# RWKV stage of a one-core vision tower: channel mixing one step behind the attention half, row normalisation on ScalarE

## What was changed

The channel mixing of a chunk moves one step later, so that step s works on the attention half of s and on the channel mixing of s-1. The steps are peeled accordingly: the first has no channel mixing, and that of the last chunk stands behind the last step. TensorE takes all six key products before the channel keys and the gate of s-1, then the transposes of s, the first tile of channel values, the transposes of s+2, and the other four tiles. The ten normalisations of a step go from VectorE to ScalarE, as x*rs + nb; GpSimd computes nb = -mean*rs with two more small operations. On VectorE the exponents stand ahead of the statistics of s+2, and both mixes (`mix_b`, `mix_a`) behind the scan.

```diff
@@ -411,6 +411,8 @@
...
         rs2 = sb("rs2", [P, NT])
+        nb1 = sb("nb1", [P, NT])
+        nb2 = sb("nb2", [P, NT])
         xn1 = sb("xn1", [P, NT, D])
...
@@ -503,10 +505,10 @@
...
         res2 = made("res2", len(GROUPS), 2)
-        ve1 = made("ve1", 1)
-        ve2 = made("ve2", 1)
-        rs1_made = made("rs1_made", 1)
-        rs2_made = made("rs2_made", 1)
+        ve1 = made("ve1", 2)
+        ve2 = made("ve2", 2)
+        rs1_made = made("rs1_made", 2)
+        rs2_made = made("rs2_made", 2)
 
...
@@ -515,7 +517,23 @@
...
 
-            return not isinstance(step[0], int) or CHUNKS * step[0] + step[1] + k < CHUNKS * LAYERS
+            return not isinstance(step[0], int) or 0 <= CHUNKS * step[0] + step[1] + k < CHUNKS * LAYERS
+
+        def layer_of(step):
+
+            return step[0] + step[1] // CHUNKS
+
+        def out_bank(s, i):
+
+            return (3 * NT * s[1] + i) % 2
+
+        def gate_bank(s, i):
+
+            return (3 * NT * (s[1] + 1) + NT + i) % 2
+
+        def value_bank(s, i):
+
+            return (3 * NT * (s[1] + 1) + 2 * NT + i) % 2
 
...
@@ -604,25 +622,31 @@
...
 
-                def root(mv, vr_, rs_, stats, ve, done, step):
+                def root(mv, vr_, rs_, nb_, stats, ve, done, step):
                     pool.wait_ge(stats.sem, stats.at(step))
...
                     nc.gpsimd.tensor_scalar(vr_, mv[:, :, 1], 1.0, EPS, ALU.mult, ALU.add).then_inc(ve.sem, 1)
+                    nc.gpsimd.tensor_scalar(nb_, mv[:, :, 0], -1.0, 0.0, ALU.mult, ALU.add).then_inc(ve.sem, 1)
+                    pool.wait_ge(ve.sem, ve.at(step, 1))
+                    nc.gpsimd.tensor_tensor(rs_, vr_, half_neg[:, 0:NT], ALU.pow).then_inc(done.sem, 1)
+                    pool.wait_ge(done.sem, done.at(step, 1))
                     pool.wait_ge(ve.sem, ve.at(step))
-                    nc.gpsimd.tensor_tensor(rs_, vr_, half_neg[:, 0:NT], ALU.pow).then_inc(done.sem, 1)
-
-                norm1 = lambda s: root(mv1, vr[:, 0, :], rs1[:], mv1_made, ve1, rs1_made, s)
-                norm2 = lambda s: root(mv2, vr[:, 1, :], rs2[:], mv2_made, ve2, rs2_made, s)
+                    nc.gpsimd.tensor_tensor(nb_, nb_, rs_, ALU.mult).then_inc(done.sem, 1)
+
+                norm1 = lambda s: root(mv1, vr[:, 0, :], rs1[:], nb1[:], mv1_made, ve1, rs1_made, s)
+                norm2 = lambda s: root(mv2, vr[:, 1, :], rs2[:], nb2[:], mv2_made, ve2, rs2_made, s)
 
                 def step(s):
-                    low_pieces(s, range(2))
+                    channel = later(s, -1) if has(s, -1) else None
+                    if channel:
+                        low_pieces(channel, range(2))
                     norm2(s)
+                    if channel:
+                        low_pieces(channel, range(2, PIECES))
                     if has(s, 2):
                         norm1(later(s, 2))
-                    low_pieces(s, range(2, PIECES))
-                    if not has(s, 1):
-                        norm1(later(s, 1))
-                    residual2(s)
+                    if channel:
+                        residual2(channel)
 
...
@@ -654,11 +678,14 @@
...
                     norm1((0, c))
+                step((0, 0))
                 with nc.gpsimd.Fori(0, LAYERS - 1) as l:
-                    for c in range(CHUNKS):
+                    for c in range(1, CHUNKS + 1):
                         step((l, c))
-                for c in range(CHUNKS):
+                for c in range(1, CHUNKS):
                     step((LAYERS - 1, c))
+                norm1((LAYERS - 1, CHUNKS))
+                residual2((LAYERS - 1, CHUNKS - 1))
 
...
@@ -723,23 +750,9 @@
...
 
-                def bank_of(s, kind, i):
-
-                    return (3 * NT * s[1] + kind * NT + i) % 2
-
-                def free_tok(s, kind, i):
-
-                    users = (res1, cr_out, cv_out)
-                    n = kind * NT + i - 2
-                    if n < 0:
-                        wait(cv_out, later(s, -1), n + NT + 1)
-                    else:
-                        wait(users[n // NT], s, n % NT + 1)
-
-                def product(s, kind, i, x, w, depth):
+                def product(s, bank, i, x, w, depth):
 
                     first, r = TILES[i]
-                    bank = bank_of(s, kind, i)
                     for m in range(depth):
...
@@ -749,16 +762,19 @@
...
                     for i, (first, r) in enumerate(TILES):
-                        free_tok(s, 0, i)
-                        product(s, 0, i, ys, Wo, NB).then_inc(wo_ready.sem, 1)
+                        if i >= 2:
+                            wait(res1, s, i - 1)
+                        elif has(s, -2):
+                            wait(cv_out, later(s, -2), NT - 1 + i)
+                        product(s, out_bank(s, i), i, ys, Wo, NB).then_inc(wo_ready.sem, 1)
 
...
                             wait(ck_relu, s, m - 1)
-                        elif has(s, 1):
-                            wait(a_out, later(s, 1), 5 + m)
+                        elif has(s, 2):
+                            wait(a_out, later(s, 2), 5 + m)
                         else:
...
@@ -775,53 +791,70 @@
...
                     for i, (first, r) in enumerate(TILES):
-                        free_tok(s, 1, i)
-                        product(s, 1, i, xr, Wcr, NB).then_inc(cr_ready.sem, 1)
-
-                def channel_values(s):
+                        if i >= 2:
+                            wait(cr_out, s, i - 1)
+                        elif has(s, 1):
+                            wait(res1, later(s, 1), NT - 1 + i)
+                        else:
+                            wait(cv_out, later(s, -1))
+                        product(s, gate_bank(s, i), i, xr, Wcr, NB).then_inc(cr_ready.sem, 1)
+
+                def channel_values(s, tiles):
                     for odd in range(2):
                         wait(ck_sq[odd], s)
-                    for i, (first, r) in enumerate(TILES):
-                        free_tok(s, 2, i)
-                        product(s, 2, i, kf, Wcv, FB).then_inc(cv_ready.sem, 1)
+                    for i in tiles:
+                        if i >= 2:
+                            wait(cv_out, s, i - 1)
+                        else:
+                            wait(cr_out, s, NT - 1 + i)
+                        product(s, value_bank(s, i), i, kf, Wcv, FB).then_inc(cv_ready.sem, 1)
 
...
 
-                def step(s):
-                    weights(wo_in, s)
-                    output(s)
-                    if has(s, 1):
-                        weights(wa_in, later(s, 1))
-                        keys(later(s, 1), range(4), later(s, -1))
-                    t2(s)
-                    if has(s, 1):
-                        keys(later(s, 1), (4, 5), None)
-                    if has(s, 2):
-                        t1(later(s, 2))
+                def channel_first(s):
                     if s[1] == 0:
...
                     weights(wcv_in, s)
-                    channel_values(s)
+
+                def step(s):
+                    channel = later(s, -1) if has(s, -1) else None
+                    weights(wo_in, s)
+                    output(s)
+                    if has(s, 1):
+                        weights(wa_in, later(s, 1))
+                        keys(later(s, 1), range(6), later(s, -2) if has(s, -2) else None)
+                    if channel:
+                        channel_first(channel)
+                    t2(s)
+                    if channel:
+                        channel_values(channel, range(1))
+                    if has(s, 2):
+                        t1(later(s, 2))
+                    if channel:
+                        channel_values(channel, range(1, NT))
 
...
                 t1((0, 1), True)
+                step((0, 0))
                 with nc.tensor.Fori(0, LAYERS - 1) as l:
-                    for c in range(CHUNKS):
+                    for c in range(1, CHUNKS + 1):
                         step((l, c))
-                for c in range(CHUNKS):
+                for c in range(1, CHUNKS):
                     step((LAYERS - 1, c))
+                channel_first((LAYERS - 1, CHUNKS - 1))
+                channel_values((LAYERS - 1, CHUNKS - 1), range(NT))
 
...
             def _(act):
-                credit(act, t1_out, t2_out, a_out, e_out, ck_relu, *ck_sq, xk_high, cr_out, cv_out)
+                credit(act, t1_out, t2_out, a_out, e_out, ck_relu, *ck_sq, xk_high, cr_out, cv_out, xn1_made, xn2_made)
                 wait = lambda m, s, j=None: act.wait_ge(m.sem, m.at(s, j))
...
@@ -830,7 +863,7 @@
...
 
-                def evict(ready, h, par, par_copied, out_, bank, s, layer, between=lambda: None):
+                def evict(ready, h, par, par_copied, out_, bank, s, layer):
 
...
@@ -841,22 +874,32 @@
...
                                                  ).then_inc(out_.sem, 1)
-                        if q == 0:
-                            between()
-
```

(146 more changed lines are left out.)

## The computation

```python
for l in range(L):
    h = layernorm(x, ln1_w[l], ln1_b[l]); hh = time_shift(h)
    xk, xv, xr = (h * m[l] + hh * (1 - m[l]) for m in (tmk, tmv, tmr))
    k, v, sr = xk @ Wk[l].T, xv @ Wv[l].T, sigmoid(xr @ Wr[l].T)
    x = x + (sr * wkv(time_decay[l], time_first[l], k, v)) @ Wo[l].T
    h = layernorm(x, ln2_w[l], ln2_b[l]); hh = time_shift(h)
    xk, xr = (h * m[l] + hh * (1 - m[l]) for m in (cmk, cmr))
    kf = square(relu(xk @ Wck[l].T))                     # 256 -> 1024
    x = x + sigmoid(xr @ Wcr[l].T) * (kf @ Wcv[l].T)     # 1024 -> 256
```

## Baseline

| | |
|---|---|
| time, median of 3 runs | 1808.89 us (1808.0 to 1811.27) |
| profiled execution: its own time, its span | 1811.84 us, 1809.9 us |
| PE (TensorE matmul) busy | 1433.7 us, 79% |
| DVE (VectorE) busy | 1314.5 us, 73% |
| ACT (ScalarE) busy | 689.1 us, 38% |
| POOL (GpSimd) busy | 576.2 us, 32% |
| mean granted TensorE clock | 0.911 |
| outputs `rw_ys` of the scan, 16 of them, start | 180.3 us to 1064.5 us |

### Profiler output for the unedited kernel

How to read it: one execution, slowest core, us unless ns; L and a number is a source line. 1 busy time by engine, 2 the same in 40 slices (tenths; PEclk the granted TensorE clock), 3 DMA queues, 4 the chain that set the end, 5 groups by cost and what they waited for, 6 DMA issues and landing times. The chain is left out here.

```text
span 1809.9 us, 26372 instructions
## 1 busy us (share of the span) xinstructions
PE 1433.7 (79%) x9168; PEld 1100.8 (61%) x9168; DVE 1314.5 (73%) x2504; ACT 689.1 (38%) x1353; POOL 576.2 (32%) x612
## 2 busy tenths in 40 slices
PE   6613899988998889889988977787877763699993
PEld 5512677766776677667766766455555542577773
DVE  3878888897999978988989872556565644656563
ACT  0002534554445524553455233122222221465652
POOL 1840133223321242223322222333535442223233
PEclk9866899999999999999999998898888895799997
DMA  5410000001000010000100000300000001454444
GB/s 189 157 65 12 13 1 1 18 12 49 1 1 18 7 54 1 1 18 7 41 1 1 1 1 31 123 1 1 25 4 21 6 27 70 155 146 94 133 90 118
DMA packets 36015, 77.54 MB, mean 43 GB/s; under 512 B 6648, under 2 KB 24504, under 8 KB 32184
## 3 DMA queue, kind: packets, MB, share of 16 engines
q1 hardware_dynamic: 28856, 66.51, 10.5%
q0 software_dynamic: 7040, 9.52, 3.1%
HBM read 56.40 MB, written 19.61 MB: 42 GB/s over the span
## 5 line engine op out<-in xcount | busy, mean ns | idle before, releaser
L769 PE MATMUL rw_ps_mat<-rw_xk,rw_Wcks 128*128 128x288 f16 x1536 | 217.4, 303 | 50.1 <-ACT rw_relu L893 28.2
L745 PE MATMUL rw_ps_tok<-rw_Wcv,rw_kf 128*128 128x256 f32 (+1 forms) x1536 | 255.2, 345 | 0.0
L745 PEld LDWEIGHTS rw_ps_tok<-rw_Wcv,rw_kf 128*128 128x128 f32 (+1 forms) x1536 | 220.9, 172 | 34.0 <-issue 8.3
L769 PEld LDWEIGHTS rw_ps_mat<-rw_xk,rw_Wcks 128*128 128x128 f16 x1536 | 153.4, 103 | 111.7 <-ACT rw_relu L893 37.4
L643 POOL TENSOR_SCALAR rw_tr<-rw_tr 128x512 f32<-128x512 f32 (+1 forms) x48 | 83.8, 1762 | 431.0 <-ACT rw_tr L905 430.8
L710 PE MATMUL rw_ps_mat<-rw_xa,rw_Wa 128*128 128x288 f32 x768 | 201.2, 420 | 4.6 <-DVE rw_xa L1052 4.6
L710 PEld LDWEIGHTS rw_ps_mat<-rw_xa,rw_Wa 128*128 128x128 f32 x768 | 147.6, 196 | 47.9 <-issue 7.3
L2137 POOL DMA_INDIRECT total<-ep_y,ep_row_i x40 | 68.0, 1699 | 175.0 <-DVE ep_y L2287 169.2
L913 ACT ACTIVATE rw_kv<-rw_ps_tok 128x256 f32<-128x256 f32 (+1 forms) x96 | 33.4, 347 | 221.5 <-PE rw_ps_tok L745 221.3
L1133 DVE RECIPROCAL rw_BB<-rw_PP 128x1152 f32<-128x1152 f32 x16 | 117.5, 7345 | 0.0
L2203 PE MATMUL ep_ps_y<-ep_W2s,ep_hids 128*128 128x256 f16 (+1 forms) x960 | 109.1, 273 | 6.8 <-ACT ep_hids L2243 4.5
(11 more groups left out here) (224 smaller groups left out, 2847.8 us busy)
## 6 DMA issues: line engine op xcount, KB each, us to landing
ep_W<-in_W SPq DMA_DIRECT2D x16, 1024.0 KB, 7.1
tok_pT<-in_patchesT SPq DMA_DIRECT2D x4, 1728.0 KB, 12.2
tok_pR<-in_patches SPq DMA_DIRECT2D x4, 1536.0 KB, 15.6
exp_in<-at_zeros SPq DMA_DIRECT2D x4, 1170.0 KB, 8.0
ep_xr<-exp_in SPq DMA_DIRECT2D x8, 520.0 KB, 4.2
rw_Wck<-in_Wck SPq DMA_DIRECT2D x16, 256.0 KB, 2.6
rw_Wcv<-in_Wcv SPq DMA_DIRECT2D x4, 1024.0 KB, 5.7
rw_Wa<-in_Wkvr SPq DMA_DIRECT2D x4, 768.0 KB, 4.3
```

Source lines behind the costliest of these rows:

```text
L745: a = nc.tensor.matmul(ps_tok[rows, bank, 0:of.stop - of.start], x[:, m, first:first + r], w[:, m, of], start=(m == 0), stop=(m == depth - 1))
L769: a = nc.tensor.matmul(ps_mat[:, 2 * (m % 2) + h, 0:HALF], Wcks[:, w, b * FF + m * P:b * FF + (m + 1) * P], xk[:, x, b, h * HALF:(h + 1) * ...
```

## Measured

The edit cost 0.59% of the run time.

The changed kernel takes 1821.82 us (median of 20 runs) against 1810.6 us before: the ratio is 1.0059, with a 95% interval of 1.0042 to 1.0076. It is slower by 11 us.

A forecast was written before the change was run, and what follows sets the result against it. TensorE was taken to bound the RWKV stage, VectorE close behind. Steady steps 28 us plus layer boundaries 5 less pipeline ends 11 gave 22 us faster: 1787 us, range 1762 to 1816.

The forecast's parts named there:

- the tail: End of the RWKV stage: two channel mixings in a row, 33.6 us of PE each, make it about 20 us longer.
- TensorE bounds the step: Full-rate RWKV step of 57.5 us: PE busy 52.4 us, with VectorE close behind at 53.7.
- the waits ahead of the channel keys go: Channel keys of s-1 no longer wait for copies of their own step: 40.7/15 = 2.7 us a step taken away.
- new waits: TensorE waits where in-order ScalarE holds key evictions behind the normalisation and the exponentials: put at 1 us a step.
- about 2 us: Net loss of time in a steady step, after old waits removed and new ones added; 14 steps give 28 us.
- the 5 us for layer boundaries: A slip or two less at layer boundaries may add 5 us of gain.
- The ends of the pipeline: First step and tail of the longer pipeline together: a net cost of 11 us.
- strongest rival: ScalarE's order makes new TensorE waits as large as those removed: about 1825 us; slower overall was given 0.19.
- the steady gain: Steady steps of the RWKV stage: about 2 us less each, 28 us over 14 steps.
- 14 us of the last step's chain: At the tail, about 14 us of the last step's statistics, root, transposes and mix are now hidden.
- The start: First step has no channel mixing but still the VectorE work, so saves only some 8 to 10 us.
- The forecast's 50 us for VectorE: Two groups of row normalisations, 1.7 us each, leave VectorE, which falls to about 50 us a step.

## Afterwards

### Why the forecast was wrong

The forecast was 1787 us, range 1762 to 1816, faster with a chance of 0.74. Measured were 1821.8 us against 1810.6.

**The main cause of the slower kernel** is the pipeline that became one step longer, with too little won in between. Its two ends cost 17 us (the tail 28.3 us more, the first two steps 11.4 us less), and the 13 steps between win only 0.7 us each, 9 us in all. With two layers in place of four the ends cost 17.6 us again, and the stage ended 15.4 us later than the old order in place of 8.4 us: fewer steps, greater loss. The remaining 4 us of the profiled execution fall into the untouched stages behind. These same stages took 683.6 to 694.5 us in the profiled executions of the different kernels, the most in the old order with two layers, and they follow the time that they spend at half clock (167 us in the old kernel, 177 in the changed one, 188 in the longest); nothing here shows that the change has a part in that.

**Right: TensorE bounds the step, and the waits ahead of the channel keys go.** Its waits for ScalarE's copies and key evictions there fell from 46 us over the stage to 3. In the 13 steps all waits ahead of the channel keys fell by 38 us, 2.9 us a step where the forecast had 2.7.

**The step that failed: new waits, put at 1 us a step; measured, 2.3.** The forecast took 2.7 us of old waits away and let ScalarE's order bring back 1 us, "about 2 us" a step, 28 us in all. ScalarE works its list in order, and the normalisation stood between its evictions of key products 1 and 2. The chain of four small GpSimd operations and 2.57 us of normalisation held two PSUM bank pairs, and TensorE waited 2.3 us in every step. So 2.9 went and 2.3 came: TensorE's idle time fell by 0.7 us a step, from 78.8 to 69.6 us over the 13 steps. Of the 24 us that are missing from the forecast's 28 + 5 us, this wait is 1.3 x 13 = 17; most of the rest is "about 2" for 1.7, one step too many, and the 5 us for layer boundaries, which no run shows by themselves. The ends of the pipeline, put at 11 us and measured at 17, add 6 us to the miss. The forecast named this failure as its strongest rival, at about 1825 us.

**Overlooked: the granted clock.** The forecast had no term for it and worked from a step in which it stayed at 1.00. Behind the new wait TensorE ran 3.4 us at half clock in 12 of the 13 steps, which costs 1.7 us beside the wait. But this is not what made the changed kernel slower than the old one, which has such stretches too: 37.6 us at half clock in its 13 steps, against 47.8; half of the difference, 5 us, is the most it can have cost. It is a gain that lay open in both.

**How wait and clock were told apart.** With the evictions moved ahead of the normalisation, the kernel took 1804.5 us (0.9973 of before), yet TensorE waited as long as it did; the wait stood elsewhere and was split into 1.6 and 0.6 us. With the order left alone and a useless product of 2.1 us put into the wait, it took 1801.3 us (0.9949 of before). The stretches at half clock in the 13 steps fell from 14 to 4 and to 1. Half the time they no longer took, 17 and 22 us, is what the 13 steps gained, 18 and 20 us. The Trainium skill, "TensorE: Matmul & The Clock Gate", section "HAM oscillation — how this bites in real kernels", describes a wait that recurs in every tile and lets the clock fall each time. The trace agrees on the pattern: 0.50 granted for 3.4 us behind the wait. The waits of that page are for DMA and 3 to 5 us long; here 2.3 us for ScalarE went with it.

**Wrong also with the clock out of it: the steady gain.** The kernel with the filled wait has 56.87 us a step against 59.07, 28.6 us over 13 steps, which looks like the forecast's 28. That is luck: 17 of them are half of the 34 us at half clock that the old order has more. About 11.5 us, 0.9 a step, are left. It shows in single steps as well: without such a stretch a usual step takes 57.0 to 57.1 us in the old order and 56.0 to 56.2 in the two repaired kernels.

**Wrong: the tail, forecast as 20 us longer, measured 28.3.** The forecast put 14 us of the last step's chain as hidden. Hidden were about 5.3: two channel mixings are 33.6 us each, and 33.6 - 28.3 = 5.3. Waits of 3.6, 0.9, 1.8 and 0.8 us, 7.1 in all, took most of the rest back, because the order for full steps was kept in the last. The start was a little better than forecast: 11.4 us against 8 to 10. Moving these orders was not tried.

**The parts.** The skewed order alone, with VectorE still normalising, took 1821.0 us (1.005 of before), the same as both parts together: VectorE became the bound at 56.5 of 58.4 us. The normalisation on ScalarE alone took 1915.7 us (1.058): in the old order it lies inside the chain that TensorE waits for (70.3 us), and the clock fell more often (126 us at half clock in 13 steps in place of 38). So the move to ScalarE loses without the skew, gains nothing with it as the orders stood, and paid only once the wait behind it was split or filled. The forecast's 50 us for VectorE held (47.8 measured).

### What to carry to other kernels

A pipeline that is one step longer pays its ends once and must win them back step by step: count the steps first (here 17 us over 13). When work is given to an engine with room, ask which of its later instructions other engines wait for; a share of 50% busy says nothing about that. A recurring wait on TensorE can cost more than its length when the clock falls behind it; here splitting or filling it won 17 to 20 us though the wait itself stayed or was filled with useless work. Before a step is taken as the usual one, its granted clock has to be compared with that of the other steps.

### What the hardware showed that was not expected

A wait of 2.3 us of TensorE in each step of 57.7 us came with 3.4 us at 1.2 GHz, with 16 f32 matmuls taking 5.84 us in place of 4.15 us; the same idle time in pieces of 1.6 and 0.6 us left 4 such stretches in 13 steps. Short pieces are no protection by themselves: the kernel before, where most of them come behind two waits of 0.8 to 1.2 us, has 11 in 13 steps. Adding 2.1 us of work to each step made the kernel 20 us faster.

VectorE's mixes took 4.26 us in place of 2.27 us for three when GpSimd worked on large tiles at the same time, and the copy of 128x32 elements ahead of them took 1.15 in place of 0.20 us. The Trainium skill, "SBUF — State Buffer", section "SBUF: two separate sides", says that GpSimd and a VectorE instruction with two SBUF inputs share a port pair that one of them holds alone for an instruction. The trace agrees in that both were slower in that stretch (GpSimd's product took 2.43 us in place of 1.27 us, while VectorE's difference beside it kept its 1.35 us), and no run here takes GpSimd's work away to prove it.

A normalisation of a 128x256 tile took 0.59 us on ScalarE and 0.40 us on VectorE; five in a row took 2.57 and 1.70 us.
